# A new order of TensorE's matmuls in the loop of a graph-attention kernel

## The edit

The adjacency add becomes a function of its own, and the order of a step becomes: adjacency add of this tile, weighted sum, difference and even scores, third bank, single scores, then banks 0 and 1 of the next tile. The row groups of four matmuls are exchanged: single scores and bank 0 go to the upper group, bank 1 and the third bank to the lower. No matmul is added or dropped.

```diff
+        def tile_behind(h, i):
+
+            g = (h - 1) * TILES + i + 1
+            return (1 + g // TILES, g % TILES) if g < HEADS * TILES else None
...
-                mm(single_ps, max_queries(h, s, GROUPS[0]), k_ops[h % 3][0:MAX_ROWS, 2 * PAIRS:N], start=True, stop=True).then_inc(singles_ready, 1)
+                g = GROUPS[1]
+                mm(single_ps, max_queries(h, s, g), k_ops[h % 3][g:g + MAX_ROWS, 2 * PAIRS:N], start=True, stop=True).then_inc(singles_ready, 1)
...
-                rows = slice(GROUPS[c > 0], GROUPS[c > 0] + SCORE_ROWS)
+                rows = slice(GROUPS[c == 0], GROUPS[c == 0] + SCORE_ROWS)
                 ins = mm(bank[:, 0:w], k_ops[h % 3][rows, t::TILES], q_ops[h % 3][rows, c0:c0 + w], start=True, stop=c != 1)
-                if c == 1:
-
-                    if h == 1:
-                        pe.wait_ge(ident_half_set, 1)
-                        pe.wait_ge(adj_split, t + 1)
-                    for part in range(2):
-                        ins = mm(bank[:, ADDED_AT - c0:w], ident_half[0:ROWS, :], adj_halves[0:ROWS, t, part * ADDED:(part + 1) * ADDED],
-                                 start=False, stop=part == 1)
-                if c:
+                if c == 2:
                     ins.then_inc(shifted_ready, 1)
+
+            def add_adjacency(h, t):
+
+                if h == 1:
+                    pe.wait_ge(ident_half_set, 1)
+                    pe.wait_ge(adj_split, t + 1)
+                c0, w = EXP_COLS[1]
+                for part in range(2):
+                    ins = mm(t_ps[:, 1, ADDED_AT - c0:w], ident_half[0:ROWS, :], adj_halves[0:ROWS, t, part * ADDED:(part + 1) * ADDED],
+                             start=False, stop=part == 1)
+                ins.then_inc(shifted_ready, 1)
...
-                    if h > 1 or i:
-                        shifted_third(h, i, 0)
-                        shifted_third(h, i, 1)
+                    add_adjacency(h, i)
+                    for tile in sums_beside(h, i):
+                        weighted_sum(*tile)
+                    if h == 1 and 1 <= i < LAG:
+                        extra_sum(i - 1)
                     if ahead:
                         diff_scores(*ahead)
                     if pairs:
                         even_scores(*pairs)
+                    shifted_third(h, i, 2)
                     if ahead:
                         single_scores(*ahead)
-                    shifted_third(h, i, 2)
-                    for tile in sums_beside(h, i):
-                        weighted_sum(*tile)
-                    if h == 1 and 1 <= i < LAG:
-                        extra_sum(i - 1)
+                    following = tile_behind(h, i)
+                    if following:
+                        shifted_third(*following, 0)
+                        shifted_third(*following, 1)
```

## The program it belongs to

```python
h = jnp.maximum(_layernorm(x, axis=-1), 0.0)
x = x + _L0_gnn_ref(h, adj, L0_gnn_weight, L0_gnn_bias)
h = jnp.maximum(_layernorm(x, axis=-1), 0.0)
x = x + _L1_gnn_ref(h, adj, adj, L1_gnn_Wq, L1_gnn_Wk, L1_gnn_Wv, L1_gnn_Wo)
# in _L1_gnn_ref, with d = 128 heads of width h = 8
q = (x @ Wq.T).reshape(d, n, h)
k = (x @ Wk.T).reshape(d, n, h)
v = (x @ Wv.T).reshape(d, n, h)
a = jnp.einsum('dnh,dmh->dnm', q, k) * scale
a = a + spatial_encoding + edge_encoding      # both are adj
a = jax.nn.softmax(a, axis=2)
out = jnp.einsum('dnm,dmh->dnh', a, v)
return out.reshape(n, h * d) @ Wo.T
```

## Where the time went without the edit

| what | value |
|---|---|
| time of the profiled execution | 436.72 us, span of its slowest core 434.8 us |
| busy share of the span | PE 95%, ACT 87%, DVE 86%, POOL 77% |
| busy in the stretch 100 to 400 us | PE 299.90, ACT 292.58, DVE 272.50, POOL 263.56 of 300 us |
| granted TensorE clock in that stretch | 1.00 |
| share of the chain that ended last | PE 81%, DVE 7% |
| exponential of banks 0 and 1 between 95.0 and 408.8 us | 166 records, median 873 ns |
| copy of the sums of a head | 455 ns |

### One profiled run, no edit

The page is one execution under the profiler, slowest core; times in us unless marked ns, Lnnn a source line. Parts: engine busy times, 40 slices in busy tenths (PEclk is TensorE's granted clock), DMA queues, the critical chain, the costliest instruction groups (busy, mean ns, idle before and its releaser), DMA issues.

```text
span 434.8 us, 9491 instructions; the slowest of 8 cores (432.1 to 434.8 us)
## 1 busy us (share of the span) xinstructions
PE 412.8 (95%) x3165; PEld 150.1 (35%) x3165; DVE 373.3 (86%) x1102; ACT 376.9 (87%) x627; POOL 335.2 (77%) x281
## 2 busy tenths in 40 slices
PE   6979987699999999999999999999999999999995
PEld 3655822233332333333233323333333233333343
DVE  4897798779999999999999999999989899997873
ACT  2746897579999999999999999999999999997751
POOL 5031588769888988898889888888989898887760
PEclk9999996579999999999999999999999999999998
DMA  6997338100101101010101010101010101001100
GB/s 175 285 338 280 72 89 178 47 6 11 38 20 25 29 18 36 13 35 11 38 12 37 9 38 12 35 11 42 7 44 2 45 10 38 1 10 40 34 2 8
DMA packets 25159, 23.75 MB, mean 55 GB/s; under 512 B 18681, under 2 KB 21795, under 8 KB 24600
## 3 DMA queue, kind: packets, MB, share of 16 engines
q1 hardware_dynamic: 25112, 23.16, 19.8%
HBM read 19.55 MB, written 3.51 MB: 53 GB/s over the span
## 4 chain that ended last, share of the span: by engine, by line
PE 81%; DVE 7%; SPq 5%; DMA 3%; ACT 2%; issue 1%; DVEq 0%; ACTq 0%
PE o_ps L1250 27%; PE t_ps L1227 14%; PE s_ps L1195 13%; PE t_ps L1234 12%; PE s_ps L1203 5%; PE s_ps L1227 2%; PE s_ps L1111 2%; SPq L424 2%; SPq L385 1%; DMA x_rows<-in_x 1%; PE s_ps L1144 1%; DVE o_rows L1021 1%; PE s_ps L1212 1%; PE t_ps L1296 1%; ACT ring L747 1%
## 5 line engine op out<-in xcount | busy, mean ns | idle before, releaser
L564 POOL TENSOR_TENSOR ring<-ring,adj_sb 124x682 f32<-124x682 f32 (+1 forms) x176 | 286.6, 1629 | 50.0 <-ACT ring L747 47.8
L747 ACT ACTIVATE ring<-t_ps 124x842 f32<-124x842 f32 x176 | 154.2, 876 | 16.8 <-PE t_ps L1234 12.1
L1250 PE MATMUL o_ps<-ring,v_sb 124*9 124x339 f32 (+4 forms) x1408 | 133.3, 450 | 0.9 <-DVE ring L1009 0.8
L988 DVE CUSTOM_DVE_ANT_0 diff<-s_ps,diff 128x512 f32<-128x512 f32 x171 | 117.2, 686 | 2.4 <-issue 2.4
L1227 PE MATMUL t_ps<-q_ops,k_ops 64*128 64x512 f16 (+1 forms) x440 | 109.9, 390 | 0.4 <-ACT ring L747 0.2
L687 ACT ACTIVATE diff<-s_ps 128x512 f32<-128x512 f32 x171 | 102.5, 599 | 4.2 <-PE s_ps L1195 3.2
L978 DVE TENSOR_REDUCE part_max<-s_ps 128x1 f32<-128x330 f32 x171 | 84.7, 495 | 0.9 <-PE s_ps L1203 0.8
L1212 PE MATMUL s_ps<-k_ops,q_ops 63*128 63x512 f16 x171 | 76.9, 450 | 0.9 <-DVE part_max L988 0.5
L1195 PE MATMUL s_ps<-pair_ops,q_ops 63*128 63x512 f16 x171 | 74.8, 437 | 1.0 <-ACT diff L687 1.0
L1009 DVE TENSOR_TENSOR ring<-s_ps,adj_sb 124x512 f32<-124x512 f32 x88 | 60.8, 691 | 13.4 <-ACT s_ps L752 12.4
L1009 DVE TENSOR_TENSOR ring<-t_ps,adj_sb 124x512 f32<-124x512 f32 x88 | 60.7, 689 | 12.7 <-ACT t_ps L752 11.6
(11 more groups left out here) (210 smaller groups left out, 350.2 us busy)
## 6 DMA issues: line engine op xcount, KB each, us to landing
adj_sb<-in_adj_t SPq DMA_DIRECT2D x2, 2708.0 KB, 23.9
k_ops<-k_split SPq DMA_DIRECT2D x68, 42.3 KB, 1.9
q_ops<-q_split SPq DMA_DIRECT2D x32, 84.6 KB, 2.4
adj_sb<-in_adj_t SPq DMA_DIRECT2D x1, 2031.0 KB, 33.6
ring<-in_wqk SPq DMA_DIRECT2D x1, 1024.0 KB, 11.4
ring<-in_adj_mine SPq DMA_DIRECT2D x1, 1001.0 KB, 11.2
v_sb<-v_rows SPq DMA_DIRECT2D x17, 47.6 KB
o_cols<-o_sb SPq DMA_DIRECT2D x45, 11.9 KB
```

The costliest lines, as they stand in the source:

```text
L564: tt(probs[t][A, cols], probs[t][A, cols], adj[A, t, cols], ALU.mult).then_inc(pool_probs, 1)
L747: nc.scalar.activation(probs[i][A, 0:EDGES[2]], pair_ps[A, 0:EDGES[2]], ACT.Exp, scale=SCALE).then_inc(exp_done, 1)
L988: nc.vector.tensor_tensor_reduce(out=d, in0=max_ps(m)[0][1], in1=d, scale=1.0, scalar=LOWEST, op0=ALU.add, op1=ALU.max, accum_out=part_max ...
L1250: ins = mm(o_ps[32 * c:32 * c + VROW, at:at + w], v_sb[b][0:ROWS, t * VROW:(t + 1) * VROW], probs[t][0:ROWS, c0:c0 + w], start=t == 0, sto ...
```

## Timing with the edit

Slower: a run takes 0.71% more time than it did.

The changed kernel takes 440.52 us (median of 8 runs, 439.49 to 441.82), the kernel before 437.23 us on the same occasions (436.31 to 439.03). The ratio is 1.0071 with a 95% interval of 1.0049 to 1.0093. The slowest core of the profiled execution spans 438.1 us.

The account below looks back on a forecast made before the run. ScalarE was taken to bound the step at 1.76 us, above TensorE's 1.67; with the wait for the copy, 1.80 us on average. Saving 0.08 us x 167 steps, 13 us, gave 424 us, range 413 to 433.

Parts of the forecast that it names:

- the sign: Whole kernel: faster, with a chance of 0.86; 0.06 for within 0.5% and 0.08 for slower.
- TensorE's own step: TensorE in the loop: adjacency 0.24, weighted sum 0.69 and row-group work 0.74 make 1.67 us a step.
- the single stretch on row groups: TensorE's scores: one stretch replaces two, two of four changes vanish, 1354 columns on each group take 0.74 us, not 0.95.
- ScalarE's own step: ScalarE in the loop: three activations of 0.59, 0.61 and 0.88 us, overlapping by 0.12 us, take 1.72 us.
- ScalarE as the pace of the ordinary steps: Loop steps: ScalarE's 1.72 us, with the copy of 0.455 us once in 11 tiles, makes 1.76 us.
- the loop from the exponential over the first banks and the adjacency add to the next exponential: Between ScalarE and TensorE in each step: needs 0.77 + 0.88 = 1.65 us and its hand-overs.
- The term for the copy: Once a head, the weighted sum behind the adjacency awaits ScalarE's copy, up to 0.6 us; 1.80 us a step taken on average.
- The slower way that was named: Next tile's first banks await the exponential each step, holding TensorE 0.3 us: about 1.91 us, 442 us; slower had chance 0.08.

## Afterwards

### Why the prediction was wrong

**The main cause of the outcome.** The change puts the weighted sum in front of the scores, and the first weighted sum of each head has to await a copy by ScalarE. TensorE stood still there for 0.81 us at a time (11.3 us in 14 heads), the scores queued behind it, and ScalarE then stood idle for 0.49 us for want of them. With the copy made one place earlier in ScalarE's order and nothing else altered, the changed kernel took 432.17 us in place of 440.52; with only the first sum of each head put back behind the scores it took 432.38 us. The wait thus costs about 8 us, more than all the rest of the change brings: without it the kernel is 1.2 to 1.3% faster than before, with it 0.7% slower. This explains the sign. The distance from the 424 us that were forecast has, for the most part, another cause: the ordinary steps between the copies, which gained far less than forecast.

**Right: TensorE's own step.** It was put at 0.74 us for the single stretch on row groups, 0.24 for the adjacency add and 0.69 for the weighted sum, 1.67 us in all. Where nothing held it, the stretch took 0.74 us (265.04 to 265.78) in the trace after, with the other two as said. The Trainium skill says in "TensorEngine Tiling (Array Packing)", Key Properties, that a change of the tiling mode drains the engine. The trace agrees in that a pair of matmuls, the longer of 512 columns, takes 0.36 us when the adjacency add follows and 0.27 us when another pair does (250.00 to 250.36, 251.29 to 251.56); the add also writes to a bank that the pair before it has just written, which these lines don't tell apart from a drain.

**Right in size: ScalarE's own step.** 1.72 us was forecast for three activations back to back; the trace has 1.74 us where none of them waits (266.52 to 268.26). That ScalarE would go at this pace in every step is what failed.

**The step that failed: ScalarE as the pace of the ordinary steps.** The prediction tested the loop from the exponential over the first banks and the adjacency add to the next exponential, found 1.65 us and its hand-overs (the gaps from one engine to the next), and let ScalarE set the pace at 1.76 us, its 1.72 us and a share of the copy. That loop took 1.77 us with its hand-overs (250.00 to 251.77). The prediction left out the loop that runs through the relu. ScalarE takes its activations in the order of the program, so its relu holds up the third bank's exponential and the next one, and the relu needs the difference scores, which now stand behind 0.69 us of weighted sum. From one start of the first banks to the next but one that is 3.68 us, 1.84 us a step. In the old order, without the sum, the same loop would be 3.68 - 0.69 = 2.99 us for two steps, an estimate, so the profile before could not show it as a wait: its steps were 1.88 us. With only ScalarE's relu and third-bank exponential exchanged, no engine having more to do, the loop was reckoned at 3.89 us beforehand; two steps measured 3.88, and the kernel took 457.43 us. No run makes this loop alone shorter. With the exchange made in TensorE's order as well it was reckoned at 3.62 us, but the ordinary steps took 1.86 us on average, where a wait for VectorE's maximum held one of them in each head; so what the steps would fall to without the loop stays open.

**The term for the copy was nearly right.** The prediction saw that the sum would meet the copy, "up to 0.6 us that it formerly hid", and by going from 1.76 to 1.80 us on average it allowed 0.44 us a head for that and the hand-overs. In the trace the sum started 0.9 us later than the 0.24 us behind the adjacency add at which it starts elsewhere, and the two steps at the copy took 4.57 us, against 3.84 with the first sum put back. But the step behind them then took 1.74 us in place of 1.94, and over the whole head the wait cost 21.13 - 20.56 = 0.57 us, 0.13 more than was allowed. It turned the sign because the gain that it was set against was some 5 us and not the 20 that 1.76 us a step would have given (0.12 x 167). The Trainium skill, in "TensorE: Matmul & The Clock Gate", Part 3, The mechanism, says of matmuls: "strict FIFO, no reordering". The trace agrees: the difference scores, which need nothing from the copy, start at 265.04, 0.68 us behind the sum that waited.

**The sum.** A head was forecast at 11 x 1.80 = 19.8 us and took 21.13. Of the 1.33 us between, 20.56 - 11 x 1.76 = 1.20 are there without the wait, and 0.57 - 0.44 = 0.13 come with it. The 1.20 lie in the ordinary steps: with the first sum put back nine of them took 16.73 us, where 1.72 us each would make 15.48, while the two at the copy took 3.84, about what two steps of ScalarE and the copy make (2 x 1.72 + 0.455 = 3.90).

**The slower way that was named** (the first banks wait for the exponential in every step and hold TensorE 0.3 us, 442 us) came near the time, in part by luck. The banks do start 0.06 us behind the exponential, and TensorE's ordinary step of 1.84 us is 0.17 us above its own 1.67. But ordinary steps became shorter than before, 1.84 against 1.88 us; what made the kernel slower lies at the copy. The forecast's own figures don't meet either: 1.67 and 0.3 make 1.97 us a step, not the 1.91 that stand there.

**The row groups** are not to blame. With the exchanged groups kept and all weighted sums back behind the scores, the kernel took 433.56 us, less than the 437.52 us of the kernel before beside it. The step was 0.01 to 0.02 us shorter; the profile shows it between difference scores and weighted sum (0.57 us in place of 0.59), and some 1 us of the gain is not traced.

### What to carry to other kernels

When work on an in-order engine is moved ahead of other work, list everything it ever waits for, the rare waits too: one that comes once in 11 steps can outweigh what the other ten gain, and it delays every engine that is fed from behind it. Then follow each loop of dependences through all in-order engines it crosses, also over two steps, and add up the distance, not the busy shares: a loop with slack before the change shows no wait in the old profile. If the busiest engines lose busy time and the kernel gets no faster, look for such a loop, and test it by exchanging two instructions so that the loop alone changes length. Price a rare wait by the time of a whole outer iteration with and without it, and not by the two steps at the spot, since the steps behind it can give some of it back (here 0.73 us at the spot and 0.57 in the head).

### What was not expected of the hardware

The profile gave the wait for the copy as "issue" with no releaser (0.81 us, 14 times), although the copy ended 0.10 us before the sum started; the two engines' timelines show it side by side. And putting the weighted sum, which uses 124 rows as the adjacency add does, behind the add in place of the difference scores, which use the row groups, saved nothing at that place: from the add to what follows it took 0.24 us both ways.
